# One Mamba and FFN block: FFN and z one body later, a reordered first body, and the scan's exponentials kept in PSUM

## What was changed

The FFN and z of tile s move from body s to body s+1, beside that tile's own scan, so the normalized inputs get two buffers and the tables have four kinds of body. The first body computes no FFN and no z, and its normalization, spline parts and conv are interleaved in another order; the last body computes the FFN and z of the last tile. The row loads of the scan are cut in halves. In the slots whose product is VectorE's, Relu and Exp write back into the PSUM bank, and VectorE multiplies out of PSUM; a scan matmul then waits for the product of two slots before in place of the Relu. The residual is added after `po` and `pd` of that tile are both done.

```diff
-FILL_SSD = {0: ("T", 0), 2: ("DT", 0), 3: ("X", 0), 4: ("GU", 0), 7: ("X", 1), 9: ("GU", 1), 11: ("DN", 0),
...
+FILL = {
+    FIRST: {0: ("T", 0), 1: ("DT", 0), **dict(enumerate([
+        ("SP", 0), ("PAT", 0), ("X", 0), ("X", 1), ("SP", 1), ("X", 2), ("X", 3), ("C", 0), ("SP", 2), ("X", 4), ("C", 1),
+        ("X", 5), ("W", "gate"), ("C", 4), ("C", 5), ("W", "up"), ("C", 2), ("C", 3)], 4))},
...
+    MID: {0: ("Z", 0), 1: ("Z", 1), 2: ("T", 0), 4: ("DT", 0), 5: ("GU", 0), 7: ("X", 0), 9: ("GU", 1), 10: ("DN", 0),
+          12: ("X", 1), 13: ("GU", 2), 15: ("DN", 1), 16: ("X", 2), 18: ("Z", 2), 19: ("X", 3), 21: ("GU", 3),
+          22: ("DN", 2), 23: ("X", 4), 25: ("GU", 4), 27: ("X", 5), 28: ("DN", 3), 29: ("Z", 3)},
+    LAST: {1: ("Z", 0), 3: ("GU", 0), 5: ("Z", 1), 7: ("GU", 1), 9: ("DN", 0), 10: ("Z", 2), 11: ("GU", 2), 13: ("DN", 1),
...
-        xnt_h, xnt_l = sb("xnt_h", [P, KT, ST], F32R), sb("xnt_l", [P, KT, ST], F32R)
+        xnt_h = [sb(f"xnt_h{b}", [P, KT, ST], F32R) for b in range(2)]
+        xnt_l = [sb(f"xnt_l{b}", [P, KT, ST], F32R) for b in range(2)]
...
-            return eng.tensor_tensor(slot, slot, gm[:, k // G, :].unsqueeze(1).broadcast_to([P, 4, P]), ALU.mult)
+            return eng.tensor_tensor(slot, src.rearrange("p (h l) -> p h l", h=4), gm[:, k // G, :].unsqueeze(1).broadcast_to([P, 4, P]), ALU.mult)
...
-                if k >= 2:
+                if k >= 2 and k - 2 in POOL_M:
                     pe.wait_ge(sm["seg_read"], 32 * r + k - 1)
+                elif k >= 2:
+                    pe.wait_ge(sm["m_dve"], m_by_dve(NQ * G - 1) * r + m_by_dve(k - 2))
...
-                        if k >= 4:
+                        slot = lm[:, k % 4, :] if k in POOL_M else pseg[k % 2][:]
+                        if k >= 4 and k in POOL_M:
                             act.wait_ge(sm["m_used"], 32 * r + k - 3)
...
-                            times_cb(V, k).then_inc(sm["m_dve"], 1)
+                            if k >= 4:
+                                dve.wait_ge(sm["m_used"], 32 * r + k - 3)
+                            times_cb(V, k, pseg[k % 2][:]).then_inc(sm["m_dve"], 1)
...
-                    project(s, B, "Z", j, win_h, win_l, j * P, P)
+                    project(s, "Z", j, r % 2, win_h, win_l, j * P)
```

More of the change, by code:

```diff
@@ L62 @@
+SLOTS = {FIRST: max(FILL[FIRST]) + 1, SECOND: NQ * G, MID: NQ * G, LAST: NQ * G}
+NOTHING = (None, 0)
+KINDS = ("gate", "up", "down")
+DT_SLOT = {FIRST: 1, SECOND: 4, MID: 4}
+LOG_SLOT = {FIRST: 5, SECOND: 7, MID: 7}
+SCAN_SLOT = {FIRST: 8, SECOND: 13, MID: 13}
+DECAY_SLOT = {FIRST: 9, SECOND: 15, MID: 15}
+SPLIT_SLOT = 15
+STAT_SLOT = {FIRST: 13, SECOND: 18, MID: 18}
+NORM_SLOT = {FIRST: 17, SECOND: 24, MID: 24}
 RESIDUAL_SLOT = 5
@@ L65, with tail, pj_order @@
 YD_LAG = 2
[L66 to L80, removed]
+NORM_PARTS_SLOT = 12
+PE_TAIL = [("YD", 30), ("GU", 5), ("YD", 31), ("DN", 4), ("GU", 6), ("CB", 0), ("BT", 0), ("OUT", 0), ("DN", 5),
+           ("GU", 7), ("OUT", 1), ("DN", 6), ("OUT", 2), ("SS", 0), ("ET", 0), ("DN", 7), ("DD", 0), ("OUT", 3),
+           ("XT", 0)]
+ACT_TAIL = [("GT", 5), ("CT", 4), ("CT", 5), ("GT", 6), ("CT", 0), ("SQ", 0), ("SQ", 1), ("CT", 1), ("BT", 0),
+            ("GT", 7), ("SQ", 2), ("CT", 2), ("SQ", 3), ("CT", 3), ("ET", 0), ("SS", 0), ("DD", 0)]
+DVE_TAIL = [("GM", 5), ("YS", 0), ("C", 4), ("Y", 0), ("C", 5), ("GM", 6), ("C", 0), ("Y", 1), ("CB", 0), ("Y", 2),
+            ("GM", 7), ("C", 1), ("Y", 3), ("C", 2), ("C", 3), ("FIN", 0), ("XT", 0)]
 SSD_PART = ("YD", "YS", "Y", "SQ", "OUT", "SS", "FIN")
 START_PART = ("CB", "BT", "DD", "ET", "XT")
-def tail(steps, A, B):
-    if A and B:
-        return steps
-    return [t for t in steps if t[0] in (SSD_PART if B else START_PART)]
-def pj_order(B):
+def tail(steps, kd):
+    if kd in (SECOND, MID):
+        return steps
+    return [t for t in steps if t[0] in (SSD_PART if kd == LAST else START_PART)]
+def pj_order(kd):
     out = []
-    for kind, j in [FILL[B][k] for k in sorted(FILL[B])] + tail(PE_TAIL, True, B):
+    for kind, j in [FILL[kd][k] for k in sorted(FILL[kd])] + tail(PE_TAIL, kd):
         out += {"T": [("T", 0), ("T", 1)], "GU": [("GATE", j), ("UP", j)], "DT": [("DT", 0)], "X": [("X", j)],
@@ L98, in pj_order, with tanh_order @@
     return out
-def tanh_order(B):
+def tanh_order(kd):
     names = {"GU": "GATE", "GT": "GATE", "Z": "Z", "ZT": "Z", "C": "C", "CT": "C"}
-    steps = [FILL[B][k] for k in sorted(FILL[B])] + tail(ACT_TAIL, True, B)
+    steps = [FILL[kd][k] for k in sorted(FILL[kd])] + tail(ACT_TAIL, kd)
     return [(names[kind], j) for kind, j in steps if kind in names]
[L108 to L112, removed]
+PJ = {kd: pj_order(kd) for kd in FILL}
+TANH = {kd: tanh_order(kd) for kd in FILL}
+PJ_BANKS = {FIRST: 4, SECOND: 2, MID: 2, LAST: 2}
 BY_ACT = ("DT", "X")
@@ L118, in m_by_dve, with pj_index, pj_bank, pj_total @@
     return sum(i not in POOL_M for i in range(k + 1))
[L121 to L137, removed]
-    by_act = kind in BY_ACT
[L140 to L154, removed]
+def pj_index(s, kind, j):
+    return PJ[kind_of(s)].index((kind, j))
+def pj_bank(s, kind, j):
+    return pj_index(s, kind, j) % PJ_BANKS[kind_of(s)]
+def pj_total(s):
+    return sum(len(PJ[kind_of(i)]) for i in range(s))
+def pj_freed(order, by_act):
+    return sum((k in BY_ACT) == by_act for k, _ in order)
+def pj_freed_total(s, by_act):
+    return sum(pj_freed(PJ[kind_of(i)], by_act) for i in range(s))
+def pj_count(s, kind, j):
+    by_act = kind in BY_ACT
+    return pj_freed_total(s, by_act) + pj_freed(PJ[kind_of(s)][:pj_index(s, kind, j) + 1], by_act)
+def pj_made(s, kind, j):
+    return pj_total(s) + pj_index(s, kind, j) + 1
+def tanh_index(s, kind, j):
+    return TANH[kind_of(s)].index((kind, j))
+def tanh_made(s, kind, j):
+    orders = [[t for t in TANH[kind_of(i)] if t[0] != "C"] for i in range(s + 1)]
+    return sum(len(o) for o in orders[:s]) + orders[s].index((kind, j)) + 1
+def u_made(s, j):
+    return CB * s + [i for kind, i in TANH[kind_of(s)] if kind == "C"].index(j) + 1
 def cols(q):
@@ L188 @@
 SPLINE_UNITS = -(-WROW // 512) + 1
+HALF = NQ // 2
+BASIS_PARTS = RPP // 4 + 1
 def spline_unit(n):
@@ L422, in _ @@
                     sp.wait_ge(sm["in_low"], 1)
+                elif kind == "down":
+                    sp.wait_ge(sm["w_trans"], W_FIRST["up"])
                 wide = FFN if kind == "down" else HID
@@ L497, in _ @@
                              stop=True).then_inc(sm["place_psum"], 1)
[L499 to L505, removed]
-                pe.wait_ge(sm["poly_t_ready"], 1)
-                pe.wait_ge(sm["basis_ready"], 2)
-                for i in range(3):
-                    for n in range(SPLINE_UNITS):
-                        m = SPLINE_UNITS * i + n
-                        if m >= len(W_BANKS):
-                            i0, n0 = divmod(m - len(W_BANKS), SPLINE_UNITS)
-                            if n0 == SPLINE_UNITS - 1:
-                                pe.wait_ge(sm["spline_dve"], i0 + 1)
-                            else:
-                                pe.wait_ge(sm["spline_act"], (SPLINE_UNITS - 1) * i0 + n0 + 1)
-                        rows, c0, c1 = spline_unit(n)
-                        nc.tensor.matmul(psum[W_BANKS[m % len(W_BANKS)]][:, 0:c1 - c0], pcoef_t[rows, i, :],
-                                         basis[rows, c0:c1], start=True, stop=True).then_inc(sm["spline_psum"], 1)
@@ new lines, in spline @@
+            def spline(i):
+                if i == 0:
+                    pe.wait_ge(sm["poly_ready"], 1)
+                    for t in range(3):
+                        last = nc.tensor.transpose(psum[W_BANKS[0]][:, t * P:(t + 1) * P],
+                                                   pcoef[:, t, :, :, :].rearrange("p a b c -> p (a b c)"), ident[:])
+                    last.then_inc(sm["poly_t"], 1)
+                    pe.wait_ge(sm["poly_t_ready"], 1)
+                for n in range(SPLINE_UNITS):
+                    m = SPLINE_UNITS * i + n
+                    if i == 0:
+                        pe.wait_ge(sm["basis_ready"], min(n + 1, BASIS_PARTS - 1) if n < SPLINE_UNITS - 1 else BASIS_PARTS)
+                    if m >= len(W_BANKS):
+                        i0, n0 = divmod(m - len(W_BANKS), SPLINE_UNITS)
+                        if n0 == SPLINE_UNITS - 1:
+                            pe.wait_ge(sm["spline_dve"], i0 + 1)
+                        else:
+                            pe.wait_ge(sm["spline_act"], (SPLINE_UNITS - 1) * i0 + n0 + 1)
+                    rows, c0, c1 = spline_unit(n)
+                    nc.tensor.matmul(psum[W_BANKS[m % len(W_BANKS)]][:, 0:c1 - c0], pcoef_t[rows, i, :],
+                                     basis[rows, c0:c1], start=True, stop=True).then_inc(sm["spline_psum"], 1)
@@ L530, in weights @@
                         continue
-                    nb = len(W_BANKS)
-                    if n >= nb:
-                        whole = W_GROUPS[n - nb][0] == "down"
```

(159 more changed lines are left out.)

385 lines of the change are left out of this document (187 added, 198 removed), and 4 rows, old and new, of the table FILL_ALONE.

## The program it belongs to

```python
xn = layernorm(x)                                # x: 2 x 2048 x 256
x + mamba(xn) + ffn(xn)

# mamba
gate, hBC, dt = split(xn @ in_proj_w.T)          # 512, 512 + 2*128, 32
xs, B, C = split(silu(conv1d(hBC, 4 taps)))      # 32 heads of 16, state 128
dt = clip(softplus(dt + dt_bias), 0, 100); Ad = -exp(A_log) * dt
# inside a chunk, and from chunk to chunk by the state
L = exp(segment_sum(Ad)); M = (C @ B.T) * L; Y_diag = M @ (xs * dt)
Y_off = (C @ state) * exp(cumsum(Ad))
y = (Y_diag + Y_off + D * xs) * silu(gate)
mamba = rmsnorm(y) * norm_w @ out_proj_w.T

# ffn: the weights are cubic splines through control points
gate_w, up_w, down_w = (catmull_rom(cp) for cp in (gate_cp, up_cp, down_cp))
ffn = (silu(xn @ gate_w.T) * (xn @ up_w.T)) @ down_w.T
```

## The kernel as it stood

| | before |
|---|---|
| median of the timed runs | 883.98 us |
| profiled execution | 889.32 us, span 887.5 us, granted clock 0.973 |
| TensorE matmul busy | 792.7 us (89%) |
| VectorE / ScalarE / GpSimd busy | 611.6 / 535.8 / 285.1 us |
| Relu out of PSUM (L913, 256 times) | 592 ns |
| Exp (L915, 256 times) | 632 ns |
| scan product on VectorE (L385, 200 times) | 729 ns |
| scan product on GpSimd (L385, 56 times) | 1315 ns |
| conv tap on VectorE (L1086, 144 times) | 845 ns |
| chain that ended last | TensorE 76%, VectorE 7%, ScalarE 5%, issue 4%, DMA 3% |

### Its profile

The page is one execution under the profiler, slowest core; times in us unless marked ns, Lnnn a source line. Parts: engine busy times, 40 slices in busy tenths (PEclk is TensorE's granted clock), DMA queues, the critical chain, the costliest instruction groups (busy, mean ns, idle before and its releaser), DMA issues.

```text
span 887.5 us, 14490 instructions
## 1 busy us (share of the span) xinstructions
PE 792.7 (89%) x5300; PEld 550.4 (62%) x5369; DVE 611.6 (69%) x975; ACT 535.8 (60%) x1029; POOL 285.1 (32%) x329
## 2 busy tenths in 40 slices
PE   0969979999899989999899989999899988998785
PEld 0458856667566856667566856667566865667333
DVE  6536746886668857886668857886768847776655
ACT  0455277754867467754867467754867467754762
POOL 4351132502442132502442132502442132403432
PEclk9989999999999999999999999999999999999967
DMA  4172200030102120030102120030102110030000
GB/s 152 49 247 47 32 25 1 8 55 26 49 7 37 23 72 1 9 56 27 48 7 38 22 72 1 9 55 26 49 6 36 24 48 1 9 55 26 25 1 24
DMA packets 33526, 33.42 MB, mean 38 GB/s; under 512 B 11312, under 2 KB 28464, under 8 KB 33072
## 3 DMA queue, kind: packets, MB, share of 16 engines
q1 hardware_dynamic: 33456, 32.50, 15.8%
HBM read 23.81 MB, written 8.68 MB: 37 GB/s over the span
## 4 chain that ended last, share of the span: by engine, by line
PE 76%; DVE 7%; ACT 5%; issue 4%; DMA 3%; another core or an unknown queue 1%; POOL 1%; SPq 0%; DVEq 0%; ACTq 0%; POOLq 0%
PE ps L558 33%; PE ps L580 17%; PE ps L618 9%; PE ps L599 4%; PE ps L749 4%; PE ps L757 3%; ACT lm L913 2%; DMA spline_w<-wv 1%; PE ps L626 1%; DVE y L1074 1%; DVE xnt_l L1097 1%; ACT lm L915 1%; PE ps L571 1%; PE ps L518 1%
## 5 line engine op out<-in xcount | busy, mean ns | idle before, releaser
L913 ACT ACTIVATE lm<-ps 128x512 f32<-128x512 f32 x256 | 151.7, 592 | 129.8 <-PE ps L599 83.4
L385 DVE TENSOR_TENSOR lm<-lm,gm 128x512 f32<-128x512 f32 x200 | 145.0, 729 | 103.4 <-ACT lm L915 103.4
L915 ACT ACTIVATE lm<-lm 128x512 f32<-128x512 f32 x256 | 161.8, 632 | 8.0
L618 PE MATMUL ps<-lm,xpad 128*32 128x128 f32 x2048 | 110.6, 291 | 26.3 <-DVE y L1074 16.4
L1086 DVE SCALAR_TENSOR_TENSOR acc<-pre,cw,acc 128x512 f32<-128x512 f32 x144 | 121.6, 845 | 9.6 <-ACT halo L868 9.5
L580 PE MATMUL ps<-wdn,inter 128*128 128x256 f32 x512 | 121.7, 380 | 0.4
L827 ACT ACTIVATE th<-ps 128x512 f32<-128x512 f32 x96 | 57.0, 594 | 94.3 <-PE ps L558 92.9
L558 PE MATMUL ps<-xnt_h,wgu_h 128*128 128x512 f32 x256 | 111.5, 436 | 0.1
L385 POOL TENSOR_TENSOR lm<-lm,gm 128x512 f32<-128x512 f32 x56 | 73.6, 1315 | 116.5 <-ACT lm L915 116.5
L618 PEld LDWEIGHTS ps<-lm,xpad 128*32 128x32 f32 x2048 | 42.4, 109 | 106.1 <-issue 74.3
L580 PEld LDWEIGHTS ps<-wdn,inter 128*128 128x128 f32 x512 | 96.8, 190 | 14.1 <-issue 1.4
(11 more groups left out here) (177 smaller groups left out, 1275.3 us busy)
## 6 DMA issues: line engine op xcount, KB each, us to landing
e_sb<-e_rows SPq DMA_DIRECT2D x64, 128.0 KB, 5.0
xin<-in_hidden_states SPq DMA_DIRECT2D x16, 256.0 KB, 3.9
res<-in_hidden_states SPq DMA_DIRECT2D x16, 256.0 KB, 3.2
out<-res SPq DMA_DIRECT2D x16, 256.0 KB, 2.3
spline_w<-wv SPq DMA_DIRECT2D x3, 1032.0 KB, 8.7
segl<-a_parts SPq DMA_DIRECT2D x96, 8.0 KB
segr<-a_parts SPq DMA_DIRECT2D x96, 8.0 KB
raw_in<-in_in_proj_w SPq DMA_DIRECT2D x1, 1376.0 KB, 6.6
```

The lines of the kernel that those rows point to most:

```text
L385: return eng.tensor_tensor(slot, slot, gm[:, k // G, :].unsqueeze(1).broadcast_to([P, 4, P]), ALU.mult)
L618: last = nc.tensor.matmul(py[32 * j:32 * j + 32, (g // 2) * P:(g // 2 + 1) * P], xpad[:, q % 2, head(g, j), :], lm[:, k % 4, j * P:(j + 1) ...
L913: nc.scalar.activation(slot, pseg[k % 2][:], ACT.Relu).then_inc(sm["seg_read"], 1)
L915: nc.scalar.activation(slot, slot, ACT.Exp, scale=-1.0).then_inc(sm["l_ready"], 1)
```

## On the chip

New time over old: 1.0492, so slower.

The changed kernel takes 928.45 us, the median of four executions (927.62 to 929.96), against 884.47 us for the kernel before in the same runs: 1.0492 times as long, 95% interval 1.0468 to 1.0517. It is 44 us slower where 26 us less were forecast.

A forecast was written before the change was run, and what follows sets the result against it. TensorE was taken to bound the kernel in the middle bodies but not at both ends; 18 us net from the ends and 8 us from the middle bodies make 858 us, range 842 to 878 us.

The forecast's parts named there:

- the gain in the seven middle bodies: Seven middle bodies: of about 6.5 us idle per body, 1 to 2 come back, 8 us in all after the price.
- The strongest way to slower: Middle bodies' scan matmuls wait for VectorE's product two slots earlier, no gain at the last body's end: 895 us; slower 0.10.
- First body: First body ends 10 to 15 us behind the up weights' load, at about 75 us instead of 117: 42 us gained.
- Last body: Last body takes in 43 us; some 20 fill holes in the scan, so it grows by 24 us.
- The two ends: First and last body together: net 18 us gained.

## Review

### Why the prediction was wrong

The kernel became 44 us slower because in the new order of the projection steps TensorE waits for one of two projection banks that VectorE releases late, and then also runs part of each body at the lower clock. It was shown by undoing only the lateness: with VectorE's part of a projection step (the gate and up products, z, the low part of the transposed inputs) put ahead of its next scan product (the multiplication of one scan slot's exponentials), and nothing else touched, the changed kernel took 878.6 us instead of 928.5. The same move in the kernel before gained 6 us, not 50, so it is the new tables that made the order matter. With one down step moved between a gate and up step and the x projection behind it, the changed kernel took 912.2 us.

**The step that failed: the gain in the seven middle bodies.** The prediction had z at the front of a body and the low transposes not needed at once, expected 1 to 2 us of each body's idle time back from that, and put new waits for the projection banks at nothing. The seven bodies gave 54 us away instead: six of them went from 600.7 to 634.9 us, the second body from 100.1 to 120.2. The prediction counted TensorE's work, which had hardly changed, and did not follow the two banks from the matmul that fills them to the instruction that empties them. In a steady body of the old tables there was one wait for a gate product, 1.8 us. The new ones have three, 3.6 us, the longest two of 1.9 and 1.3 us where a gate and up step stands two slots ahead of an x projection with nothing between. The wait of 1.1 us for the low transposes did go, but two z steps now stand right ahead of the transposes, which wait 2.3 us for z to be read out. In all TensorE waits 9.0 us of a steady body against 5.2. The chain behind one such wait: the tanh was ready at 520.4 us, but VectorE took the gate product at 524.7 us, since the residual, the state and the next slot's scan product stood ahead of it in its queue; of that time VectorE was idle for 1.86 us, waiting for the inputs of the state (1.11) and of the scan product (0.75). The Trainium skill's page "PSUM — Partial Sum Buffer" (Engine vs sequencer instructions) says that VectorE's queue is strictly first in, first out. The trace agrees with it here: the gate product, with its tanh ready, stood behind those 1.86 us of idle time.

**The clock made the waits dearer.** At both of the long waits of the steady body the granted clock fell to the lower of its two levels (1.2 of 2.4 GHz): it was 0.77 in the five microseconds from 523.4 us, where TensorE had waited 1.93 us, and 0.66 in those from 573.4 us, at a wait of 1.34 us, and matmuls started 0.43 us apart instead of 0.23. Read in windows of half a microsecond, this body had 6.8 us at the lower level, the body of the kernel before 3.4, and a steady body with VectorE's order changed none. At half speed, half of that time is lost. So of the 6.2 us that a steady body got longer (106.4 against 100.2), 3.8 are more waiting and 1.7 the clock. Over the seven bodies it was 45.5 us at the lower level against 13.6, about 16 of the 54 us; TensorE's idle time grew by 31 us. The remaining 7 us or so are not assigned, apart from the down weights' transposes in the second body.

**The strongest way to slower was named wrongly.** The prediction had a scan matmul waiting for VectorE's product as the risk, and put it at 895 us. Its own terms do not add up to that: 1 us for six pairs of slots in each of seven bodies is 42 us, which on the forecast 858 is 900 already, and without the gain in the last body some 20 more. Put alone into the kernel before, that part cost 5 us (889.0 us); taken out of the changed kernel, the time went up by 18 us, to 946.6. With it alone TensorE did wait for the product, 20.2 us in all, but the product itself got shorter, 685 against 729 ns.

**First body: right in the number, by two misses that cancel.** It was to end 42 us earlier and ended 47 us earlier, at 70.8 us. It was to end 10 to 15 us behind the up weights' load, landing near 59 us as before; that load was issued at 47.8 us and landed near 53, and the body ended some 17 us behind it. Nor did the load limit it any longer: the transposes of the up weights waited 3.63 us for VectorE, which was still making the low part of the gate weights. TensorE's idle time in this body hardly changed, 117.8 - 87.9 = 29.9 us before and 27.2 us after: it got shorter by the work that left, not by filling holes.

**Last body: right in kind, too small in size.** It was to grow by 24 us and grew by 33.2, to 102.2 us. Of the 43 us that came, 20 were to fit into holes, and 10 did. Most of that was the clock: TensorE was at the lower level for 26.7 us of this body before and 12.7 after, which gives 7 us back, while of its idle time there, 21.2 us before, 17.8 us are still there after. With VectorE's parts put ahead it was 94.5 us, a growth of 25.6, so 7.6 us of the miss were again VectorE's order.

**What would have been without the bank waits.** With VectorE's order changed in both kernels they took 878.6 and 877.6 us. The two ends then gave 17.0 us, close to the 18 forecast, but the second body was 9.0 us longer and the other six together 8.2, so nothing was gained. The forecast of 8 us back from the middle bodies fails even then. Why they stay longer was not tried apart; the second body has the down weights' transposes and a mean clock of 0.98.

### What to carry to other kernels

When projection steps are moved, follow each shared bank to the instruction that reads it out and to what stands ahead of that in its engine's queue; a table that leaves TensorE's work as it was can still lose 6 us a body of 100, as here. Between a matmul whose result must be read out and the next one that needs its bank, put work that needs neither (here a down step of 1.73 us), or let the read-out go ahead of work whose input isn't ready. Moving work from one end of a pipeline to the other gains only the idle time that it really fills at its new place, less what it leaves open at the old one. Idle time in a window of the kernel before is not all to be had: of 21.2 us in the last body 3.4 were filled.

### What the runs showed of the hardware

VectorE's product of 128x512 float32 took 685 ns on average from PSUM and 729 ns from SBUF in the old tables, 686 and 776 ns in the new ones. But the medians are the same, 688 to 692 ns in all four. The difference is in a few slow products, up to 1.38 us in the old tables and 1.81 in the new ones. Sorted by whether the timeline has a GpSimd instruction beside them, the products from SBUF took 0.69 us or less without one, and 0.85 (old tables) and 0.93 us (new tables) on average with one; those from PSUM took 0.69 us or less either way. So the place of the operand alone did not make the product longer; the long ones go with work on GpSimd at the same time, and only where the operand was in SBUF. No run here takes GpSimd's work away to test that.

ScalarE's Exp took 632 ns from SBUF to SBUF and 582 ns within PSUM, both in the changed kernel's trace too. The Relu out of PSUM took a median of 597 ns into SBUF and 582 ns into PSUM there.

TensorE's clock fell to the lower level in steady bodies whose longest single wait was 1.9 us, with TensorE busy for 97 of 106 us.
